# Five of eight units fetch their last row by copies from SP and ACT instead of four

## The diff under test

Within eight units, units 1, 3, 4, 6 and 7 now leave out their 16th gather. SP copies 72 of the 128 rows of each, ACT the other 56. `ACT_PLAN` says which of them ACT issues in which iteration (unit ahead, first row, count): 32 to 40 rows, all at the place between the exponential of the softmax (`probs`) and the copy of its transpose (`probs_t`). The part that ACT issued at the head of some iterations, ahead of the exponential, is gone. A semaphore of head 1 counts the rows of unit 1, whose first ones ACT issues in the last iterations of the tile before. SP's tile loop is regrouped so that two whole tiles make a pass; what it stores and loads stays. Left out of the diff below are the same renamings where TensorE and DVE turn a unit's indices, and the last wait of ACT.

```diff
 PAD_TILES = 3
-LATE_HEADS = (1, 3, 5, 7)
-SP_ROWS = 88
-ACT_ROWS = ((88, 20), (108, 20))
+PERIOD = 8
+LATE_UNITS = (1, 3, 4, 6, 7)
+LATE_BUFFERS = 5
+SP_ROWS = 72
+ACT_PLAN = {0: [(3, 72, 32)], 1: [(3, 104, 24), (4, 72, 12)], 2: [(4, 84, 32)], 3: [(4, 116, 12), (6, 72, 24)],
+            4: [(6, 96, 32)], 5: [(7, 72, 32)], 6: [(7, 104, 24), (9, 72, 16)], 7: [(9, 88, 32), (9, 120, 8)]}
 LATE = TOPK - 1
...
 
-def late_count(t, h):
-
-    return t * len(LATE_HEADS) + LATE_HEADS.index(h) + 1
+def is_late(u):
+
+    return u % PERIOD in LATE_UNITS
+
+
+def late_count(b, u):
+
+    periods, first = b * (UNITS // PERIOD) + u // PERIOD, u % PERIOD
+    return periods * len(LATE_UNITS) + LATE_UNITS.index(first) + 1
+
+
+def late_buffer(u):
+
+    return LATE_UNITS.index(u % PERIOD) % LATE_BUFFERS
 
...
 
-        def fetch_rows(eng, h, first, count):
+        def fetch_rows(eng, u, first, count):
 
             _, at = nc.values_load_multi_w_load_instructions(
-                late_index[:, LATE_HEADS.index(h), first:first + count], engines=[eng.engine],
+                late_index[:, late_buffer(u), first:first + count], engines=[eng.engine],
                 min_val=0, max_val=(HEADS * NUM_KV - 1) * ROW_BYTES,
                 skip_runtime_bounds_check_because="an index is h * NUM_KV plus two positions below NUM_KEYS")
             for i in range(count):
                 p = first + i
-                eng.dma_start(rows[p:p + 1, h % RING, LATE, :].bitcast(mybir.dt.uint8),
-                              table_bytes[bass.ds(at[i], ROW_BYTES)].unsqueeze(0)).then_inc(late_rows_in[h], 16)
+                eng.dma_start(rows[p:p + 1, u % RING, LATE, :].bitcast(mybir.dt.uint8),
+                              table_bytes[bass.ds(at[i], ROW_BYTES)].unsqueeze(0)).then_inc(late_rows_in[u % HEADS], 16)
 
...
             sp.dma_start(x_in[:, 0, :], x_tiles[2]).then_inc(x_in_ready[0], 16)
-            def fetch_late_rows(t, h):
-                if h not in LATE_HEADS:
+            def fetch_late_rows(t, late, u):
+                if not is_late(u):
                     return
-                sp.wait_ge(late_index_ready, late_count(t, h))
+                sp.wait_ge(late_index_ready, late)
                 sp.sem_inc(sp_gate, 1)
-                sp.wait_ge(combined, t * HEADS + h + 1)
+                sp.wait_ge(combined, t * HEADS + u % HEADS + 1)
                 sp.sem_inc(sp_gate, 1)
                 for first in range(0, SP_ROWS, SP_LOAD):
-                    fetch_rows(sp, h, first, min(SP_LOAD, SP_ROWS - first))
+                    fetch_rows(sp, u, first, min(SP_LOAD, SP_ROWS - first))
 
...
 
-            def one_tile(t, i):
+            def one_tile(t, late, i, first=False):
                 for h in range(HEADS):
-                    fetch_late_rows(t, h)
-                    if h == 1:
-                        store_result(t - 1, i)
+                    u = i * HEADS + h
+                    fetch_late_rows(t, late + late_count(0, u) if is_late(u) else 0, u)
+                    if h == 1 and not first:
+                        store_result(t - 1, 1 - i)
                     if h == 4:
-                        result_landed(t - 1)
-                        load_x_in(t, i)
-
-            for h in range(HEADS):
-                fetch_late_rows(0, h)
-                if h == 4:
-                    load_x_in(0, 1)
-            with sp.Fori(0, (BATCH * TILES - 2) // 2) as t2:
+                        if not first:
+                            result_landed(t - 1)
+                        load_x_in(t, 1 - i)
+
+            per_pair = late_count(0, 2 * HEADS + LATE_UNITS[0]) - 1
+            one_tile(0, 0, 0, first=True)
+            one_tile(1, 0, 1)
+            with sp.Fori(0, BATCH * TILES // 2 - 1) as t2:
                 for i in range(2):
-                    one_tile(t2 * 2 + 1 + i, i)
-            t = BATCH * TILES - 1
-            one_tile(t, 0)
-            store_result(t, 1)
-            result_landed(t)
+                    one_tile(t2 * 2 + 2 + i, (t2 + 1) * per_pair, i)
+            store_result(BATCH * TILES - 1, 1)
+            result_landed(BATCH * TILES - 1)
             for j in range(2):
...
             pool.memset(gnn_out[:, BATCH * TILES * P:], 0.0).then_inc(memsets_made, 1)
-            with pool.Fori(0, BATCH * TILES) as t:
-                for h in range(HEADS):
-                    s = t * HEADS + h
+            with pool.Fori(0, BATCH * UNITS // PERIOD) as period:
+                for u in range(PERIOD):
+                    h, s = u % HEADS, period * PERIOD + u
                     pool.wait_ge(index_ready, s + 1)
                     pool.sem_inc(pool_gate, 1)
                     pool.wait_ge(combined, s + 1)
                     pool.sem_inc(pool_gate, 1)
                     for g, (first, last) in enumerate(GROUPS):
-                        for k in range(first, last - (last == TOPK and h in LATE_HEADS)):
+                        for k in range(first, last - (last == TOPK and is_late(u))):
                             pool.indirect_dma_start(
...
 
-            def fetch_late_rows(b, c, part):
-
-                first, count = ACT_ROWS[part]
-                for u in range(UNITS):
-                    if u % HEADS in LATE_HEADS and c == max(u - (PREP_AHEAD - 1), 0) + part:
-                        act.wait_ge(late_index_ready, late_count(b * TILES + u // HEADS, u % HEADS))
-                        act.sem_inc(act_gate, 1)
-                        fetch_rows(act, u % HEADS, first, count)
+            def fetch_late_rows(b, c):
+
+                for ahead, first, count in ACT_PLAN[c % PERIOD]:
+                    u = c // PERIOD * PERIOD + ahead
+                    act.wait_ge(late_index_ready, late_count(b, u))
+                    act.sem_inc(act_gate, 1)
+                    fetch_rows(act, u, first, count)
 
...
                     copy_scores(u + 2, u % 2)
+            act.wait_ge(late_index_ready, 1)
+            for c in range(PERIOD):
+                for ahead, first, count in ACT_PLAN[c]:
+                    if ahead == PERIOD + 1:
+                        fetch_rows(act, 1, first, count)
 
...
                         act.sem_inc(act_gate, 1)
-                        fetch_late_rows(b, c, 1)
                     if c > 0:
...
                             front_x2_t(b * TILES + ti + 1, (ti + 1) % 2)
-                        fetch_late_rows(b, c, 0)
+                        fetch_late_rows(b, c)
                     if c > 0:
...
                     if c < UNITS:
-                        gathers = GROUPS[2][1] - GROUPS[2][0] - (h in LATE_HEADS)
-                        pe.wait_ge(rows_in[2][h], (b * TILES + ti + 1) * (16 * gathers))
+                        gathers = GROUPS[2][1] - GROUPS[2][0] - is_late(c)
+                        of_head = [GROUPS[2][1] - GROUPS[2][0] - is_late(u) for u in range(h, 2 * HEADS, HEADS)]
+                        pairs, odd = b * (TILES // 2) + ti // 2, ti % 2
+                        pe.wait_ge(rows_in[2][h], pairs * (16 * sum(of_head)) + 16 * sum(of_head[0:odd + 1]))
                         combine(c, PE_ROWS - 2, PE_ROWS - 2 + gathers)
-                        if h in LATE_HEADS:
+                        if is_late(c):
                             pe.wait_ge(late_rows_in[h], 16 * P)
```

More of the change, by code:

```diff
@@ L171, in build @@
         late_column = sb("late_column", [P, 1])
-        late_index = sb("late_index", [1, len(LATE_HEADS), P], i32)
+        late_index = sb("late_index", [1, LATE_BUFFERS, P], i32)
         weight = sb("weight", [P, HEADS, TOPK])
@@ L220, in build @@
             sem(n) for n in ("late_column_made", "late_turned", "late_index_ready"))
-        late_rows_in = {h: sem(f"late_rows_in{h}") for h in LATE_HEADS}
+        late_rows_in = {h: sem(f"late_rows_in{h}") for h in sorted({u % HEADS for u in LATE_UNITS})}
         combined, kv_ready, kq_mm, kq_ready = sem("combined"), sem("kv_ready"), sem("kq_mm"), sem("kq_ready")
@@ L500, in _ @@
                         candidate_exp(s + PICK_AHEAD)
+            act.wait_ge(late_rows_in[1], 16 * (P - SP_ROWS))
         @block.tensor
@@ L578, in score, with turn_late_index @@
                    fold[:, h, :, :].rearrange("p s k -> p (s k)"), start=True, stop=True).then_inc(scores_mm, 1)
-            def turn_late_index(t, h):
-                if h in LATE_HEADS:
-                    pe.wait_ge(late_column_made, late_count(t, h))
+            def turn_late_index(b, u):
+                if is_late(u):
+                    pe.wait_ge(late_column_made, late_count(b, u))
                     nc.tensor.transpose(ps_late, late_column[:, :], ident[:, :]).then_inc(late_turned, 1)
@@ L600, in _ @@
                     turn_late_index(0, u - 2)
-                    if u - 2 in LATE_HEADS:
+                    if is_late(u - 2):
                         pe.wait_ge(late_index_ready, late_count(0, u - 2))
@@ L618, in _ @@
                            start=True, stop=True).then_inc(sim_ready, 1)
```

(16 more changed lines are left out.)

## What the kernel has to compute

```python
x = x + gnn(layernorm(x), adj, ...)
# the second block, on layernorm(x)
q = (x @ Wq).reshape(b, n, HEADS, DIM) * DIM ** (-0.5)
kv_scores, indices = _pk(x, Wq_pk, pk_keys)          # top 16 of 16 x 16 sums of the two halves' top 16
ind = indices + offsets[None, None, :, None]
k = jnp.einsum('bnhk,bnhkd->bnhd', kv_scores, keys_table[ind])
v = jnp.einsum('bnhk,bnhkd->bnhd', kv_scores, values_table[ind])
sim = jnp.einsum('bihd,bjhd->bhij', q, k)
sim = jnp.where(causal, sim, neg)
attn = jax.nn.softmax(sim, axis=-1)
out = jnp.einsum('bhij,bjhd->bhid', attn, v)
x = x + out.transpose(0, 2, 1, 3).reshape(b, n, HEADS * DIM) @ Wo
```

## Baseline

| what | value |
|---|---|
| median of three runs | 10143.44 us (10140.73 to 10144.58) |
| the profiled execution's own time | 10142.58 us |
| its span | 10140.5 us |
| GpSimd busy | 7516.2 us (74%) |
| DVE busy | 7117.2 us (70%) |
| TensorE busy | 5109.8 us (50%) |
| ACT busy | 1806.0 us (18%) |
| chain that ended last | GpSimd 73%, issue 24%, TensorE 1%, DVE 1% |
| granted TensorE clock | 0.711 of full speed |
| row copies issued | 22,528 by SP, 10,240 by ACT |

### Profiler output for the unedited kernel

The page is one execution under the profiler, slowest core; times in us unless marked ns, Lnnn a source line. Parts: engine busy times, 40 slices in busy tenths (PEclk is TensorE's granted clock), DMA queues, the critical chain, the costliest instruction groups (busy, mean ns, idle before and its releaser), DMA issues.

```text
span 10140.5 us, 159994 instructions
## 1 busy us (share of the span) xinstructions
PE 5109.8 (50%) x18400; PEld 3823.4 (38%) x18400; DVE 7117.2 (70%) x32144; ACT 1806.0 (18%) x5568; POOL 7516.2 (74%) x7945
## 2 busy tenths in 40 slices
PE   6554454554545445454444445445454454554545
PEld 3333343333333333333333333333333343433333
DVE  5776767767667667677677677676776776767767
ACT  3111111111111111111111111111111111111111
POOL 2777777777777777777777777777777777777776
PEclk8776766767767677676777777677677676767767
DMA  2333333333333333333333333333333333333333
GB/s 59 111 110 110 110 110 110 110 111 110 110 110 110 111 110 110 110 110 110 110 110 110 110 110 110 110 110 110 110 110 110 110 111 110 110 110 110 110 110 102
DMA packets 476317, 1101.30 MB, mean 109 GB/s; under 512 B 162352, under 2 KB 220336, under 8 KB 475056
## 3 DMA queue, kind: packets, MB, share of 16 engines
q0 software_dynamic: 380928, 1040.70, 35.9%
q1 hardware_dynamic: 73616, 38.31, 1.5%
q10 hardware_dynamic: 20640, 11.58, 0.5%
HBM read 1085.74 MB, written 4.19 MB: 107 GB/s over the span
## 4 chain that ended last, share of the span: by engine, by line
POOL 73%; issue 24%; PE 1%; DVE 1%; ACTq 0%; POOLq 0%; ACT 0%; DMA 0%; DVEq 0%
POOL big L338 73%; PE bank L537 0%; ACTq L243 0%; PE bank L564 0%; PE bank L548 0%; POOLq L332 0%; PE bank L607 0%; DMA big<-table,row_index 0%; DMA keys_sb<-keys_t 0%; POOLq L335 0%; POOLq L333 0%; PE bank L511 0%; ACT big L386 0%; PE bank L519 0%; DVE h_stats L726 0%
## 5 line engine op out<-in xcount | busy, mean ns | idle before, releaser
L338 POOL DMA_INDIRECT big<-table,row_index x7936 | 7515.0, 947 | 2604.0 <-issue 2602.1
L607 PE MATMUL bank<-big,diags 128*128 128x256 f32 x8192 | 3123.5, 547 | 3861.0 <-DMA big<-table,row_index 3758.1
L607 PEld LDWEIGHTS bank<-big,diags 128*128 128x128 f32 x8192 | 2227.5, 286 | 4556.3 <-issue 3398.7
L867 DVE SCALAR_TENSOR_TENSOR bank<-big,weight,bank 128x256 f32<-128x256 f32 x3072 | 1504.5, 490 | 107.9
L947 DVE TENSOR_TENSOR bank<-bank,causal 128x128 f32<-128x128 f32 x512 | 152.3, 297 | 1323.7 <-PE bank L617 1323.3
L485 ACT ACTIVATE probs_t<-bank 128x512 f32<-128x512 f32 (+3 forms) x512 | 223.5, 437 | 4207.2 <-PE bank L632 3522.5
L473 ACT ACTIVATE probs<-bank,neg_max 128x512 f32<-128x512 f32 (+3 forms) x512 | 269.7, 527 | 2381.2 <-issue 1987.6
L852 DVE TENSOR_TENSOR diags<-bank,weight 128x1024 f32<-128x1024 f32 x513 | 619.7, 1208 | 53.7 <-issue 53.7
L648 PE MATMUL bank<-probs_t,v_store 128*128 128x128 f32 x2560 | 439.3, 309 | 254.2 <-ACT probs_t L485 254.1
L648 PEld LDWEIGHTS bank<-probs_t,v_store 128*128 128x128 f32 x2560 | 419.6, 221 | 329.2 <-ACT probs_t L485 298.0
L632 PE MATMUL bank<-ident,probs 128*128 128x128 f32 x1280 | 277.2, 322 | 492.8 <-DVE probs L942 492.6
(11 more groups left out here) (125 smaller groups left out, 7763.1 us busy)
## 6 DMA issues: line engine op xcount, KB each, us to landing
big<-table SPq DMA_DIRECT2D x22528, 1.0 KB
big<-table ACTq DMA_DIRECT2D x10240, 1.0 KB
big<-table,row_index POOLq DMA_INDIRECT x7936, 2.9
x_in<-x SPq DMA_DIRECT2D x67, 64.0 KB
v_store<-x SPq DMA_DIRECT2D x16, 256.0 KB, 2.7
out<-result SPq DMA_DIRECT2D x64, 64.0 KB
k_store<-adj SPq DMA_DIRECT2D x1, 1024.0 KB, 11.5
diags<-wqpk_t ACTq DMA_DIRECT2D x1, 512.0 KB, 8.1
```

Source lines behind the costliest of these rows:

```text
L338: pool.indirect_dma_start(out=rows[:, h % RING, k, :], out_offset=None, in_=table, in_offset=bass.IndirectOffsetOnAxis(ap=row_index[:, h, ...
L607: mm(ps_kv[:, 0:2 * P], diags[:, c % 2, k, :], rows[:, (c % HEADS) % RING, DVE_ROWS + k, :], start=(k == 0), stop=False)
L867: own.add(v.scalar_tensor_tensor(out=ps_part[:, 0:2 * P], in0=rows[:, r, k, :], scalar=weight[:, h, k:k + 1], in1=ps_part[:, 0:2 * P], op0 ...
```

## Forecast, written ahead of the run

The prediction took GpSimd's gathers to stay the bound: 10143 us less 80 us for the gathers removed gives 10,063 us, a little more for lags at the ends 10,068 us, range 10,055 to 10,160.

## Measured

Change in run time: +8.3%.

| kernel | ACT's copies per tile | time, us | ratio to the kernel before |
|---|---|---|---|
| before | 160 | 10142.24 (10140.73 to 10144.58) | |
| changed | 280 | 10984.58 (10981.76 to 10987.61) | 1.083 (1.0818 to 1.0843) |

The change made the kernel 842 us slower; forecast were 10,068 us. These are lines of the changed kernel's page: GpSimd's busy time, the shares of the chain that ended last, the group of its gathers, which answers to the earlier trace rows, and the groups in which TensorE and ACT come to `probs_t`.

The account below looks back on a forecast made before the run.

Parts of the forecast that it names:

- One gather less per tile gains 80 us: On GpSimd's chain of gathers: 64 gathers fewer in all, at 1.25 us each, save 80 us.
- SP has time for its 360 copies per tile: On SP: 360 row copies at 0.396 us take 143 us of the new 153.8 us tile, so SP should hold.
- ACT needs 145 to 158 us per tile, 151 on average: ACT's whole loop over a tile, estimated just under the 153.8 us of GpSimd's gathers.
- eight iterations of 17.8 us: ACT's full-width iterations in a tile: 6.2 + 11 + 0.6 us each, called about 18 us.
- 11 us of issue per unit: ACT's 32 to 40 row copies in one iteration, put at 10 to 13 us.
- 6.2 us from `k_now`: ACT's time from `k_now` to its first copy, taken from the kernel before.
- 0.6 for `probs_t`: ACT's `probs_t` after the copies, 0.60 us as in the kernel before.
- Lags of a few us are taken up by the ring: Between ACT and GpSimd's gathers: the ring of four units would absorb lags of a few us.
- The iteration that waits for `t_std`: ACT's iteration with a 5.46 us wait behind a table load, expected to become about 24 us.
- The strongest way to the other side: ACT's serial copies need 157 us per tile and ACT becomes the bound: 10,250 us; chance of slower 0.20.

## Review

### Why the prediction was wrong

The main cause: ACT's loop became longer than GpSimd's. In each unit ACT now copies its 32 to 40 rows in series between two activations, after waiting for TensorE and DVE, and TensorE and DVE then wait for ACT. A tile of that loop took 168.4 us, measured over four tiles, where 123 gathers take 153.8. With 120 of the 280 copies per tile left out and all else of the change kept, the kernel took 10,068.0 us and GpSimd bound it again; with 40 left out it took 10,151.7 us and ACT bound it. The changed kernel took 10,984.6, so a copy costs about 0.33 us of the kernel's time.

- **One gather less per tile gains 80 us: right, and hidden.** With ACT's copies cut to 160 per tile the kernel came out 77 us under the kernel before. With all 280, GpSimd's waits for slots of the ring and for indices came to 987 us.
- **SP has time for its 360 copies per tile: right.** With ACT's copies cut to 160 per tile and SP's 360 kept, the gathers set the pace, and SP still waited 376 us in all for results to store, about 6 us a tile. In the changed kernel, slowed by ACT, it had 28 us to spare ahead of one store.
- **ACT needs 145 to 158 us per tile, 151 on average: wrong.** This is the step that failed. The loop was the right one, but a tile of it took 168.4 us, 17.4 more, in two halves. The terms that I wrote down, eight iterations of 17.8 us and 6 us more for the one that waits for `t_std`, add up to about 149 us at the full width and to less at narrower ones. So they do not reach the 151, and by them the gap is some 20 us.
  - *Copies and loads.* I took 11 us of issue per unit, 88 us per tile, and one load inside the stretch ahead of it. Measured were 96.5 us per tile from the first copy to the last of each iteration, because four iterations in eight hold a second fetch, whose load lies between the copies. There are twelve loads of addresses per tile, of 1.67 us in the middle. With 280 copies kept, when each load fetched four addresses only, in 0.49 us, the kernel took 10,083.0 us.
  - *Everything else in the iteration.* It took 168.4 - 96.5 = 71.9 us per tile, where my 151 left 151 - 88 = 63. I took 6.2 us from `k_now`, ACT's first step once a unit's sum is done, to the first copy, and 0.6 for `probs_t`, from a row of the kernel before. In four of the eight iterations of the full-width tile the copies now begin 9.0 to 9.5 us after `k_now`. In the kernel before TensorE came to ACT's questions straight from its sums; now it sits idle for ACT's copies, and answers at a granted clock of 0.52 of full speed. Eight matmuls with `v_store` took 2.07 us, not 1.05. With 14 more matmuls per unit to keep TensorE busy, the kernel took 10,512.5 us, 472 less, or 7.4 us a tile. The change itself altered the duration that I carried over. My sum also had no term for the turn from one graph to the next. That iteration took 28.9 us (from 5601.21 to 5630.09 us), and its copies began 18.3 us after `k_now`; without the copies it took some 10 us more than the others, or 2.4 us a tile. It was there to be read in the kernel before, where it took 28.8 us (from 5160.68 to 5189.51 us).
- **"Lags of a few us are taken up by the ring": it holds only for a loop that is faster on average.** At 168.4 against 153.8 us ACT falls behind in every tile; the ring fills, and GpSimd waits for a slot.
- **The iteration that waits for `t_std`, a square root once a tile, takes about 24 us: right in its number, by luck.** In one graph's four tiles it took 22.3 to 24.8 us. But I had counted a wait of 5.46 us for its input `t_mv`. At the full width that wait was 0.51 us. The exponential (`probs`) began late instead, 7.0 us after `k_now` and not 4.4, and a second load lay among the copies.
- **The strongest way to the other side, ACT as the bound, 157 us a tile and 10,250 us: the mechanism was right**, but its price too low by 735 us and its chance, 0.20, too low with it. With a forecast of 151 against 153.8, an error of 2% in ACT's terms already turned the outcome; the range should have said so.

Is it the amount or the one place? Both together. 160 copies at the one place cost nothing (10,068.0 us); 280 copies with 68 of them moved to the head of the iteration cost little (10,133.8 us, ACT still the bound); 240 at the one place took 10,151.7 us, and only 280 there cost 842 us. At the head the copies run while ACT would wait for DVE's `neg_max`, the maxima of the softmax (2.70 us in one full-width iteration), or for a table load; at the one place nothing fills those waits. The savings of the runs don't add up, since none can pass the gathers' 10,068 us.

### What to carry to other kernels

Issuing transfers is work, though it does not count as busy time: ACT was 16% busy and bound the kernel. Before moving issue work to an engine that sits in a round trip with others, add up its whole iteration (the issues, the address loads, each reply that it waits for), and if the sum comes within a few per cent of the bound, treat the outcome as open. Put such work where the engine waits anyway, and don't carry over the reply times of another engine that the change will leave idle.

### What the runs showed of the hardware

- The time of a load of addresses into registers goes with their number: on ACT 0.49 us in the middle for four and 0.95 and 1.68 us for a load of 12 and one of 24 in the changed kernel; on SP, most of whose loads are of 32, 2.04 us in the middle. The Trainium skill's page "DMA: Bandwidth & Descriptors", section "Latency and other measured facts", states a floor of about 600 ns for `tensor_load`; here the shortest took 478 ns, less than that, and a load's size costs up to 1.6 us on top.
- Extra matmuls that nothing reads made the kernel faster, by 472 us: TensorE's mean granted clock rose from 0.704 to 0.836.
